# Attention terms that wait one by one, and another order of VectorE's last instructions, in a graph-attention and layernorm kernel

## Chip, cores and metric

The kernel runs on one core of a Trainium2 chip. The metric is the device time of one execution in microseconds. The names of the engines are those of the profile: PE is TensorE (its weight loads are PEld), DVE is VectorE, ACT is ScalarE, POOL is GpSimd, and SP is SyncE, which issues all DMAs here.

## What is computed

Inputs are x (128 elements of 128 x 512, float32), an adjacency of 128 x 128 for each element, and three weights of 512 x 512. For each element:

```python
output = x @ weight; q = x @ wq; k = x @ wk
alpha = q @ k.T
alpha = maximum(alpha, 0) * (adj != 0)
alpha = softmax(alpha, axis=1)     # over the batch's first node index
result = layernorm(x + alpha @ output)
```

The layernorm has no scale and no shift of its own, and eps is 1e-5.

## The kernel before

**Products in three terms.** Every float32 operand of a matmul is split into a high part (rounded to fp32r by an ACT copy) and a low part (the rest, by a subtraction on DVE or POOL). A product is then the sum of high x high, high x low and low x high, three matmuls into one PSUM tile. So an operand is complete only when its `_lo` tile is written, and the `_lo` tile is always written after the `_hi` tile.

**Staging.** 128 elements are handled in 32 groups of 4 (`PACK`), and the groups in 17 units: unit 0 holds group 0, units 1 to 15 two groups (8 elements) each, unit 16 the last group. At the head of a unit PE runs 14 `product`s (two j, seven k each, in the order 1, 6, 7, 5, 4, 3, 2), which make the unit's q from x (or from sums and differences of blocks of x, `t_hi` and `t_lo`). DVE adds them up (`sum_u2` to `sum_c11`), ACT and POOL and DVE split the sums into `moving_hi` and `moving_lo`. Then come the unit's elements. For each element E, PE runs `left(E)` and `right(E)` (12 matmuls of 384 and 12 of 256 columns, which make v = x @ weight and the scores in `vs_psum`) and, one element behind, `attend(E - 1)` (3 matmuls of 512 columns into `out_psum`). The attention of a unit's last element stands among the next unit's products, right behind product k=6 of j=0.

**The chain of one element.** PE's `right(E)` releases DVE's `mask_scores` (`alpha`) and `find_max` (`neg_max`). ACT takes the exponentials, DVE inverts their sum, ACT writes `probs_hi`, DVE writes `probs_lo`. ACT copies v to `v_hi`, DVE subtracts to `v_lo`. `attend(E)` needs all four. Then DVE adds the residual, takes statistics (`statistics`, `mean_variance`, `add_eps`), POOL raises to the power -0.5 (`rstd`, `inverse_deviation`), DVE makes `shift` (`find_shift`), ACT normalises, SP stores.

**What sets the order.** Each engine's program is written out by hand; there are only semaphores between engines, and each engine takes its own instructions in order. For the change these places matter:

- `attend` (L460 to L467) waits for `probs_lo_done`, `v_lo_done` and `h_done` (the residual of two elements before, which frees the PSUM tile), and then issues its three matmuls.
- On DVE (L931 to L956) the first element of a unit has `split_v` ahead of `split_probs`; in all others `split_probs` stands ahead of `split_v`. For element e of a unit from the fifth on (e from 4, counted from 0), the order is `mask_scores(e)`, `find_shift(e-4)`, `find_max(e)`, `residual(e-2)`, `invert_sum(e)`, `statistics(e-2)`, `split_probs(e)`, `mean_variance(e-2)`, `split_v(e)`, `add_eps(e-2)`.
- On ACT (L619 to L633) the order for such an element is `normalise(e-4)`, `exponentials(e)`, `split_probs(e)`, `split_v(e)`, and then, for e of 4 and 5, `split_x` of the next unit's first group (`x_hi`), for 6 and 7 `split_t` of it (`t_hi`).
- On POOL (L734 to L748): `x_lo` of the unit's own second neighbour (L730, L731), `t_lo` (L732, L736), the `t_sum`s of the next group, then its `x_lo` at e of 4 and 5 and its `t_lo` at 6 and 7, and behind each of these the `rstd` of element e-2.
- On PE, product k=6 of j=0 waits for the first half of `t_lo`, and product k=5 of j=0 for its second half (L395 to L407).
- The last elements are drained by L959 to L971 on DVE, L634 on ACT, L749 on POOL and L333 on SP.

Of the kernel before, what the change touches and what calls it, by code (L numbers as in the profile page):

```python
# [13 lines left out]
PACK = 4  # L14
# [17 lines left out]
def graph_attention_layernorm(  # L32
# [6 lines left out]
    out: bass.AP,  # L39
):  # L40
    GROUPS, _, FREE = xT.shape
    D = w.shape[1] // (FREE // (PACK * P))
    CH = D // P
# [8 lines left out]
    def elements(u):  # L52
        return [PACK * g + e for g in UNITS[u] for e in range(PACK)]
# [6 lines left out]
    def unit_of(g):  # L60
        return (g + 1) // 2
# [5 lines left out]
    with ExitStack() as ctx:  # L67
# [5 lines left out]
        def sb(name, shape, dt):  # L73
            size = 4
            for n in shape[1:]:
                size *= n
            offset = at[0]
            at[0] += (size + 31) // 32 * 32
            return sb_at(name, shape, dt, offset)

        def psum(name, shape):
            return ctx.enter_context(nc.psum_tensor(name, shape, F32))

        def sem(name):
            return ctx.enter_context(nc.semaphore(name))
# [20 lines left out]
        v_hi = sb("v_hi", [P, 2, D], F32R)  # L106
        v_lo = sb("v_lo", [P, 2, D], F32R)
        alpha = sb("alpha", [P, 2, P], F32)
        exps = sb("exps", [P, 2, P], F32)
        probs_hi = sb("probs_hi", [P, 2, P], F32R)  # L110
        probs_lo = sb("probs_lo", [P, 2, P], F32R)
# [22 lines left out]
        out_psum = psum("out_psum", [P, 2, D])  # L134
# [54 lines left out]
        v_hi_done = sem("v_hi_done")  # L189
        v_lo_done = sem("v_lo_done")  # L190
# [4 lines left out]
        probs_hi_done = sem("probs_hi_done")  # L195
        probs_lo_done = sem("probs_lo_done")
        out_summed = sem("out_summed")
        h_done = sem("h_done")
# [10 lines left out]
        def reached(eng, semaphore, count):  # L209
            if count > 0:  # L210
                eng.wait_ge(semaphore, count)
# [127 lines left out]
        def _(pe):  # L339
# [5 lines left out]
            for i in range(CH):  # L345
                nc.tensor.matmul(m_banks[i], wqk_raw[:, 0, i * P:(i + 1) * P], wqk_raw[:, 0, D:2 * D],
                                 start=True, stop=False)
            for j in range(CH - 1):
                pe.wait_ge(wqk_lo_done, j + 1)
                for i in range(CH):  # L350
                    for n, (a, b) in enumerate(((wqk_hi, wqk_hi), (wqk_hi, wqk_lo), (wqk_lo, wqk_hi))):
                        mm = nc.tensor.matmul(m_banks[i], a[:, j, i * P:(i + 1) * P], b[:, j, D:2 * D],  # L352
                                              start=False, stop=(j == CH - 2 and n == 2))
# [104 lines left out]
                mm.then_inc(right_summed, 1)  # L458

            def attend(E):  # L460
                pe.wait_ge(probs_lo_done, E + 1)
                pe.wait_ge(v_lo_done, E + 1)
                reached(pe, h_done, E - 1)
                for n, (pr, v) in enumerate(((probs_hi, v_hi), (probs_hi, v_lo), (probs_lo, v_hi))):
                    mm = nc.tensor.matmul(out_psum[:, E % 2, :], pr[:, E % 2, :], v[:, E % 2, :],  # L465
                                          start=(n == 0), stop=(n == 2))
                mm.then_inc(out_summed, 1)  # L467

            for u in range(LAST + 1):
                here = elements(u)  # L470
                if u == 0:
                    for o in range(CH):
                        project(o)
                    pe.wait_ge(w_lo_done, CH)
                    pe.wait_ge(q0_lo_done, 1)
                    left(0)
                    pe.wait_ge(q0_lo_done, CH)
                    right(0)
                else:
                    for j in range(2):  # L480
                        for k in PRODUCTS:
                            product(u, j, k)
                            if j == 0 and k == 6:
                                attend(here[0] - 1)
                    pe.wait_ge(c11_done, nth(u, 0))
                    left(here[0])
                    right(here[0])
                for e, E in enumerate(here[1:], 1):
                    if e >= 2:
                        pe.wait_ge(v_lo_done, E - 1)  # L490
                    right(E)
                    left(E)
                    attend(E - 1)
            attend(ELEMENTS - 1)

        @block.scalar
# [256 lines left out]
        def _(dve):  # L753
# [82 lines left out]
            def residual(E):  # L836
                dve.wait_ge(rows_loaded[E % RING], 16 * (E // RING + 1))
                dve.wait_ge(out_summed, E + 1)
                nc.vector.tensor_tensor(x_rows[:, E % RING, :], out_psum[:, E % 2, :], x_rows[:, E % RING, :],
                                        ALU.add).then_inc(h_done, 1)  # L840

            def statistics(E):
                dve.wait_ge(h_done, E + 1)
                nc.vector.bn_stats(stats[:, E % COLS, :], x_rows[:, E % RING, :]).then_inc(stats_done, 1)

            def mean_variance(E):
                dve.wait_ge(stats_done, E + 1)
                nc.vector.bn_aggr(mean_var[:, E % COLS, :], stats[:, E % COLS, :]).then_inc(mean_var_done, 1)

            def add_eps(E):  # L850
                c = E % COLS
                dve.wait_ge(mean_var_done, E + 1)
                nc.vector.tensor_scalar(var_eps[:, c:c + 1], mean_var[:, c, 1:2], EPS, None, ALU.add).then_inc(var_eps_done, 1)  # L853

            def find_shift(E):
                c = E % COLS
                dve.wait_ge(rstd_done, E + 1)
                nc.vector.scalar_tensor_tensor(shift[:, c:c + 1], mean_var[:, c, 0:1], -1.0, rstd[:, c:c + 1],  # L858
                                               ALU.mult, ALU.mult).then_inc(shift_done, 1)
# [99 lines left out]
            tail = elements(LAST)  # L959
            find_shift(tail[0])  # L960
            residual(tail[2])
            statistics(tail[2])
            mean_variance(tail[2])
            add_eps(tail[2])
            find_shift(tail[1])
            residual(tail[3])
            statistics(tail[3])
            mean_variance(tail[3])
            add_eps(tail[3])
            find_shift(tail[2])  # L970
# [29 lines left out]
```

## Time and profile before

| | us |
|---|---|
| median of 3 runs | 888.25 (886.18 to 888.44) |
| the profiled execution | 888.66, of which the span is 886.8 |
| PE busy | 871.1 (98% of the span) |
| DVE busy | 720.0 (81%) |
| POOL busy | 655.9 (74%) |
| ACT busy | 495.3 (56%) |

The span is the time between the first and the last instruction that the profile shows; 1.86 us of the profiled execution lie around it. A busy time counts an engine as busy from the start to the end of each instruction. PE's ends are modelled, and its matmuls overlap, so that its progress is read from the distance between two starts, not from the length of one. A DVE or POOL instruction that is held up after its start shows a longer time than its neighbours of the same kind. PE's granted clock is at its full level over all 40 slices of the page.

### The profile page before, as it was taken

How to read it: one execution, taken by the hardware profiler on the slowest of the kernel's cores; microseconds unless marked ns; L12 is line 12 of the kernel's file. 1: busy time of each engine (PE TensorE's matmuls, PEld its weight loads, DVE VectorE, ACT ScalarE, POOL GpSimd, SP SyncE). 2: the span in 40 equal slices, each digit the busy share in tenths (PEclk: the TensorE clock that was granted, in tenths of full speed). 3: DMA queues.
4: the chain of work that ended last, by engine and by line, in shares of the span. 5: the costliest groups of instructions: out<-in, count | busy, mean ns of one | idle time of the engine just before them, and what ended most of it. 6: DMA issues, size and time to landing. Idle time of an engine off the chain costs nothing.

```text
span 886.8 us, 13884 instructions
## 1 busy us (share of the span) xinstructions
PE 871.1 (98%) x4898; PEld 784.9 (89%) x4898; DVE 720.0 (81%) x1590; ACT 495.3 (56%) x948; POOL 655.9 (74%) x481
## 2 busy tenths in 40 slices
PE   9999999999999999999999999999999999999996
PEld 5879989898898989989898898989989898898996
DVE  3887878889787888878878787887878878788775
ACT  5554655646565564654646556464664646556454
POOL 3998696877868778697877868778687786968530
PEclk9999999999999999999999999999999999999999
DMA  8151533525243351533616334252533616334141
GB/s 307 36 190 49 181 98 107 186 65 196 97 133 129 105 193 60 167 98 105 201 51 204 103 114 149 95 189 73 166 96 107 202 49 191 119 101 162 40 140 48
DMA packets 46869, 113.10 MB, mean 128 GB/s; under 512 B 5200, under 2 KB 5200, under 8 KB 42576
## 3 DMA queue, kind: packets, MB, share of 16 engines
q1 hardware_dynamic: 46800, 112.22, 38.7%
q8 instruction: 39, 0.64, 0.3%
q14 instruction: 30, 0.25, 0.1%
HBM read 78.64 MB, written 33.55 MB: 127 GB/s over the span
## 4 chain that ended last, share of the span: by engine, by line
PE 89%; DVE 5%; POOL 3%; ACT 1%; issue 1%; DMA 0%; ACTq 0%; DVEq 0%; POOLq 0%
PE vs_psum L439 26%; PE vs_psum L430 19%; PE vs_psum L455 18%; PE q_psum L430 14%; PE out_psum L465 10%; DVE probs_lo L828 2%; POOL t_sum L665 1%; DVE v_lo L833 1%; ACT v_hi L529 1%; POOL t_lo L670 1%; DVE alpha L810 1%; POOL s_lo L681 1%; POOL x_lo L641 1%; DVE neg_max L817 0%; PE out_psum L352 0%
## 5 line engine op out<-in xcount | busy, mean ns | idle before, releaser
L641 POOL TENSOR_TENSOR x_lo<-xT_raw,x_hi 128x1024 fp32r<-128x1024 f32 x62 | 149.4, 2421 | 83.8 <-ACT x_hi L502 65.1
L546 ACT ACTIVATE x_rows<-x_rows,shift,rstd 128x512 f32<-128x512 f32 x128 | 102.7, 815 | 167.6 <-DVE shift L858 163.4
L670 POOL TENSOR_TENSOR t_lo<-t_sum,t_hi 128x1024 fp32r<-128x1024 f32 x62 | 150.2, 2433 | 47.7 <-ACT t_hi L510 47.7
L439 PE MATMUL vs_psum<-moving_hi,x_hi 128*128 128x384 f32 x512 | 171.9, 336 | 0.0
L439 PE MATMUL vs_psum<-moving_hi,x_lo 128*128 128x384 f32 x512 | 171.6, 335 | 0.0
L439 PE MATMUL vs_psum<-moving_lo,x_hi 128*128 128x384 f32 x512 | 171.6, 335 | 0.0
L455 PE MATMUL vs_psum<-moving_hi,x_hi 128*128 128x256 f32 x512 | 143.9, 281 | 1.5 <-DVE moving_lo L876 1.5
L455 PE MATMUL vs_psum<-moving_hi,x_lo 128*128 128x256 f32 x512 | 144.5, 282 | 0.0
L455 PE MATMUL vs_psum<-moving_lo,x_hi 128*128 128x256 f32 x512 | 144.3, 282 | 0.0
L687 POOL TENSOR_TENSOR rstd<-var_eps,minus_half 128x1 f32<-128x1 f32 x128 | 73.7, 576 | 79.2 <-DVE var_eps L853 79.2
L676 POOL TENSOR_TENSOR moving_lo<-tmp,moving_hi 128x512 fp32r<-128x512 f32 (+1 forms) x96 | 119.4, 1267 | 11.4 <-ACT moving_hi L523 11.4
L766 DVE TENSOR_TENSOR tmp<-q_psum,tmp 128x512 f32<-128x512 f32 (+1 forms) x112 | 74.7, 672 | 42.2 <-ACT tmp L518 21.6
L828 DVE SCALAR_TENSOR_TENSOR probs_lo<-exps,inv_sum,probs_hi 128x128 fp32r<-128x128 f32 x128 | 99.4, 776 | 7.5 <-ACT probs_hi L540 7.5
L523 ACT ACTIVATE moving_hi<-tmp 128x512 fp32r<-128x512 f32 (+1 forms) x128 | 76.5, 610 | 47.8 <-DVE tmp L766 47.8
L455 PEld LDWEIGHTS vs_psum<-moving_hi,x_hi 128*128 128x128 f32 x512 | 96.9, 189 | 6.2 <-DVE moving_lo L876 1.8
L455 PEld LDWEIGHTS vs_psum<-moving_lo,x_hi 128*128 128x128 f32 x512 | 97.0, 189 | 4.4
L455 PEld LDWEIGHTS vs_psum<-moving_hi,x_lo 128*128 128x128 f32 x512 | 97.3, 190 | 0.0
L439 PEld LDWEIGHTS vs_psum<-moving_hi,x_hi 128*128 128x128 f32 x512 | 96.6, 189 | 0.6
L439 PEld LDWEIGHTS vs_psum<-moving_lo,x_hi 128*128 128x128 f32 x512 | 96.6, 189 | 0.6
L529 ACT ACTIVATE v_hi<-vs_psum 128x512 fp32r<-128x512 f32 x128 | 75.1, 587 | 38.0 <-DVE alpha L810 32.8
L439 PEld LDWEIGHTS vs_psum<-moving_hi,x_lo 128*128 128x128 f32 x512 | 96.1, 188 | 0.0
L858 DVE SCALAR_TENSOR_TENSOR shift<-mean_var,rstd 128x1 f32<-128x1 f32 x128 | 89.0, 695 | 8.5 <-POOL rstd L687 8.5
(117 smaller groups left out, 2057.6 us busy)
## 6 DMA issues: line engine op xcount, KB each, us to landing
xT_raw<-xT SPq DMA_DIRECT2D x32, 1024.0 KB, 5.7
x_rows<-rows SPq DMA_DIRECT2D x128, 256.0 KB, 3.9
y_rows<-x_rows SPq DMA_DIRECT2D x128, 256.0 KB, 2.9
adj<-adjT SPq DMA_DIRECT2D x32, 256.0 KB, 4.4
wqk_raw<-wqkT SPq DMA_DIRECT2D x4, 512.0 KB, 5.2
w_raw<-w SPq DMA_DIRECT2D x1, 1024.0 KB, 10.2
```

The lines of the kernel that those rows point to most:

```text
L430: mm = nc.tensor.matmul(to, weight(tiles, k, jj, j), operand(x, t, u, k, jj), start=(n == 0), stop=(n == 5))
L439: mm = nc.tensor.matmul(vs_psum[:, E % 2, V0:V0 + LEFT], data[:, slot, i, E % PACK, :], mov[:, i, 0:3, :], start=(n == 0), stop=(n == 3 * ...
L455: mm = nc.tensor.matmul(vs_psum[:, E % 2, V0 + LEFT:S0 + P], data[:, slot, i, E % PACK, :], mov[:, i, 3:q + 1:q - 3, :], start=(n == 0), s ...
L465: mm = nc.tensor.matmul(out_psum[:, E % 2, :], pr[:, E % 2, :], v[:, E % 2, :], start=(n == 0), stop=(n == 2))
L523: nc.scalar.activation(q_out(moving_hi, u, chunk, h), c, ACT.Copy).then_inc(c_hi_done, 1)
L529: nc.scalar.activation(v_hi[:, E % 2, :], vs_psum[:, E % 2, V0:V0 + D], ACT.Copy).then_inc(v_hi_done, 1)
L546: nc.scalar.activation(x_rows[:, E % RING, :], x_rows[:, E % RING, :], ACT.Identity, bias=shift[:, c:c + 1], scale=rstd[:, c:c + 1]).then_ ...
L641: nc.gpsimd.tensor_tensor(x_lo[:, g % 3, 2 * part:2 * part + 2, :, :], xT_raw[:, 2 * part:2 * part + 2, :, :], f32(x_hi[:, g % 3, 2 * part ...
L670: nc.gpsimd.tensor_tensor(t_part(t_lo, u, g, 2 * part), t_sum[:, 2 * part:2 * part + 2, :, :], f32(t_part(t_hi, u, g, 2 * part)), ALU.subt ...
L676: nc.gpsimd.tensor_tensor(q_out(moving_lo, u, chunk, h), c, f32(q_out(moving_hi, u, chunk, h)), ALU.subtract).then_inc(c_lo_done, 1)
L828: nc.vector.scalar_tensor_tensor(probs_lo[:, E % 2, :], exps[:, E % 2, :], inv_sum[:, c:c + 1], f32(probs_hi[:, E % 2, :]), ALU.mult, ALU. ...
L858: nc.vector.scalar_tensor_tensor(shift[:, c:c + 1], mean_var[:, c, 0:1], -1.0, rstd[:, c:c + 1], ALU.mult, ALU.mult).then_inc(shift_done, 1)
```

## The change

`attend` no longer waits for everything ahead of its first matmul. It waits for `h_done`, `v_hi_done` and `probs_hi_done` and issues high x high. For the first element of a unit it then waits for `v_lo_done` and issues `probs_hi` x `v_lo`, and then waits for `probs_lo_done` and issues `probs_lo` x `v_hi`; for all others it is the other way round. The count and the shapes of the matmuls are the same. On DVE, the instructions for the last elements come in another order.

```diff
--- before.py
+++ after.py
@@ -458,12 +458,21 @@
                 mm.then_inc(right_summed, 1)
 
             def attend(E):
+
+
+                reached(pe, h_done, E - 1)
+                out, first = out_psum[:, E % 2, :], E == elements(unit_of(E // PACK))[0]
+                pe.wait_ge(v_hi_done, E + 1)
+                pe.wait_ge(probs_hi_done, E + 1)
+                nc.tensor.matmul(out, probs_hi[:, E % 2, :], v_hi[:, E % 2, :], start=True, stop=False)
+                if first:
+                    pe.wait_ge(v_lo_done, E + 1)
+                    nc.tensor.matmul(out, probs_hi[:, E % 2, :], v_lo[:, E % 2, :], start=False, stop=False)
                 pe.wait_ge(probs_lo_done, E + 1)
-                pe.wait_ge(v_lo_done, E + 1)
-                reached(pe, h_done, E - 1)
-                for n, (pr, v) in enumerate(((probs_hi, v_hi), (probs_hi, v_lo), (probs_lo, v_hi))):
-                    mm = nc.tensor.matmul(out_psum[:, E % 2, :], pr[:, E % 2, :], v[:, E % 2, :],
-                                          start=(n == 0), stop=(n == 2))
+                mm = nc.tensor.matmul(out, probs_lo[:, E % 2, :], v_hi[:, E % 2, :], start=False, stop=first)
+                if not first:
+                    pe.wait_ge(v_lo_done, E + 1)
+                    mm = nc.tensor.matmul(out, probs_hi[:, E % 2, :], v_lo[:, E % 2, :], start=False, stop=True)
                 mm.then_inc(out_summed, 1)
 
             for u in range(LAST + 1):
@@ -959,12 +968,12 @@
             tail = elements(LAST)
             find_shift(tail[0])
             residual(tail[2])
+            find_shift(tail[1])
             statistics(tail[2])
+            residual(tail[3])
             mean_variance(tail[2])
+            statistics(tail[3])
             add_eps(tail[2])
-            find_shift(tail[1])
-            residual(tail[3])
-            statistics(tail[3])
             mean_variance(tail[3])
             add_eps(tail[3])
             find_shift(tail[2])
```

## Rows read from the trace of the kernel before

**Rows 1.** Waits: engine, line, what ended it; us in total, times, longest.
```profile
PEld out_psum L465 <- DVE probs_lo L828: 7.7, 16, 0.5
...
PEld vs_psum L430 <- issue: 6.3, 15, 2.0
```

**Rows 2.** Chain that ended last: start us, us, what, count.
```profile
871.23 2.08 PE vs_psum L439 x12
...
873.31 0.70 PE out_psum L465 x3
```

**Rows 3.** Timeline round a unit's first attention: start us, us, engine, line, out<-in, [idle].
```profile
392.92 4.76 POOL L641 TENSOR_TENSOR x_lo<-xT_raw,x_hi 128x1024 fp32r<-128x1024 f32 x2 [1.23 <-DVE moving_lo L803]
...
396.57 1.25 DVE L828 SCALAR_TENSOR_TENSOR probs_lo<-exps,inv_sum,probs_hi 128x128 fp32r<-128x128 f32 x1
...
397.39 0.34 PE L439 MATMUL vs_psum<-moving_hi,x_lo 128*128 128x384 f32 x1
...
397.88 0.50 PE L465 MATMUL out_psum<-v_hi,probs_hi 128*128 128x512 f32 x1 [0.15 <-DVE probs_lo L828]
...
398.22 0.40 PE L465 MATMUL out_psum<-v_lo,probs_hi 128*128 128x512 f32 x1
```

**Rows 4.** Timeline at that unit's end, where product k=6 starts.
```profile
422.82 2.40 POOL L670 TENSOR_TENSOR t_lo<-t_sum,t_hi 128x1024 fp32r<-128x1024 f32 x1 [2.88 <-ACT t_hi L510]
...
425.09 0.40 PE L430 MATMUL vs_psum<-x_hi,m_lo 128*128 128x512 f32 x1
...
425.34 0.19 PEld L430 LDWEIGHTS vs_psum<-t_hi,s_hi 128*128 128x128 f32 x1 [0.29 <-issue]
...
425.68 0.40 PE L430 MATMUL vs_psum<-t_lo,s_hi 128*128 128x512 f32 x1
...
428.74 0.19 PEld L430 LDWEIGHTS q_psum<-t_hi,s_hi 128*128 128x128 f32 x1
```

**Rows 5.** Timeline of DVE, ACT and POOL in the second half of that unit.
```profile
408.42 0.55 POOL L687 TENSOR_TENSOR rstd<-var_eps,minus_half 128x1 f32<-128x1 f32 x1
...
408.81 0.29 DVE L810 SCALAR_TENSOR_TENSOR alpha<-vs_psum,adj 128x128 f32<-128x128 f32 x1 [0.78 <-PE vs_psum L455]
...
408.94 1.28 POOL L665 TENSOR_TENSOR t_sum<-xT_raw,t_sum 128x512 f32<-128x512 f32 x1
...
409.02 1.22 DVE L858 SCALAR_TENSOR_TENSOR shift<-mean_var,rstd 128x1 f32<-128x1 f32 x1
...
413.49 0.15 DVE L858 SCALAR_TENSOR_TENSOR shift<-mean_var,rstd 128x1 f32<-128x1 f32 x1
...
413.62 2.40 POOL L641 TENSOR_TENSOR x_lo<-xT_raw,x_hi 128x1024 fp32r<-128x1024 f32 x1 [3.40 <-ACT x_hi L502]
...
415.42 0.58 ACT L529 ACTIVATE v_hi<-vs_psum 128x512 fp32r<-128x512 f32 x1
...
416.76 0.14 DVE L853 TENSOR_SCALAR var_eps<-mean_var 128x1 f32<-128x1 f32 x1
...
417.02 2.41 POOL L641 TENSOR_TENSOR x_lo<-xT_raw,x_hi 128x1024 fp32r<-128x1024 f32 x1 [0.44 <-ACT x_hi L502]
...
417.15 0.29 DVE L810 SCALAR_TENSOR_TENSOR alpha<-vs_psum,adj 128x128 f32<-128x128 f32 x1 [0.25 <-PE vs_psum L455]
...
417.36 2.08 DVE L858 SCALAR_TENSOR_TENSOR shift<-mean_var,rstd 128x1 f32<-128x1 f32 x1
```

**Rows 6.** Timeline of DVE and POOL, two meetings earlier in that unit.
```profile
380.18 0.55 POOL L687 TENSOR_TENSOR rstd<-var_eps,minus_half 128x1 f32<-128x1 f32 x1
...
380.26 0.15 DVE L858 SCALAR_TENSOR_TENSOR shift<-mean_var,rstd 128x1 f32<-128x1 f32 x1
...
383.38 5.09 POOL L676 TENSOR_TENSOR moving_lo<-tmp,moving_hi 128x512 fp32r<-128x512 f32 x4
...
383.39 0.14 DVE L858 SCALAR_TENSOR_TENSOR shift<-mean_var,rstd 128x1 f32<-128x1 f32 x1
```

**Rows 7.** Timeline of the kernel's end.
```profile
882.64 1.57 ACT L546 ACTIVATE x_rows<-x_rows,shift,rstd 128x512 f32<-128x512 f32 x2 [0.99 <-DVE shift L858]
```

## The prediction

> **What bounds the kernel now.** I read the waits of PE and PEld first, then the distances between PE's starts, then the timelines of all engines round each place where a distance is too long. Where nothing holds PE, its matmuls follow each other at 2.08/12 = 0.173 us (384 columns) and 0.70/3 = 0.233 us (512 columns) [rows 2]. Measured against that, two places in each two-group unit are late, and nothing between them is.
>
> The first is the attention of the unit's first element. POOL works through two `x_lo` subtractions without a gap from 392.92 to 397.68, DVE's `probs_lo` starts at 396.57 and ends only at 397.82, and PE, whose last `left` matmul started at 397.39, starts the attention at 397.88 instead of 397.56, and its second matmul 0.34 after that instead of 0.23 [rows 3]. That is 0.32 + 0.11 = 0.43 us. The 15 units from 1 to 15 all show it, with 0.43 to 0.47; the waits have 16 stops of PEld on `probs_lo`, one of them in unit 0, with 7.7 us together [rows 1].
>
> The second is product k=6 at the next unit's head. POOL's `t_lo` ends at 422.82 + 2.40 = 425.22, the weight load starts at 425.34, and from 425.09 to 425.68 two matmul steps take 0.59 instead of 0.46 [rows 4]: 0.13 us, at the heads of units 2 to 15, so 14 times (the group of 15 in [rows 1] has these and one of 2.0 us at unit 1's head). So POOL's chain ends at practically the moment at which PE needs it. This decides everything below: time that PE wins at the first place is kept only if `t_lo` is ready earlier too.
>
> **The change part by part.**
>
> *Attention, first element of a unit.* No instruction is added but waits. At 397.56 `v_hi`, `v_lo` and `probs_hi` are ready: `probs_lo` starts only after `probs_hi`, and DVE does `split_v` before it. High x high starts at 397.56, the `v_lo` term at 397.79, and the third is due at 398.03. In the stalled case a weight load at 397.88 let the next matmul but one start 0.34 later, where an undisturbed load precedes it by 0.46, so a load can come about 0.12 late for nothing. The third load would be due at 397.79 and can come at 397.88, as `probs_lo` is unchanged. So the stall goes: PE wins D = 0.43 us. Bounds: if the slack of 0.12 doesn't hold, up to 0.1 stays per unit (1.5 us in 15); satisfied waits cost nothing visible, since `attend` with its three waits stands at the undisturbed distance elsewhere, and at the most 0.03 each (two more in 128 attentions, 7.7 us as the far bound, which I don't take, as the nearest rows, the undisturbed 0.233 right behind three waits [rows 2], say zero).
>
> *Attention, the other elements.* Their parts are all there before PE comes, but for the last element of all. Zero.
>
> *Does `t_lo` follow?* I go through the chain behind the first attention, with PE D = 0.43 earlier. Up to element 3 of the unit DVE and ACT don't wait for PE in a way that matters; POOL's order is fixed by its own work. Then, with before's times in brackets:
>
> - `alpha(4)` waits for PE (408.81, after 0.78 of idle time [rows 5]), so it comes at 408.38. `shift(0)` follows at 408.59 (409.02). Before, it came 0.08 after POOL had started a `t_sum` (408.94) and stood until that ended, 1.22 us. Now it meets the small `rstd` (408.42 to 408.97). Such a meeting doesn't hold it: at 380.26 a `shift` ran in 0.15, 0.08 into an `rstd` [rows 6], and so in all 16 of its kind. So it ends at 408.74 instead of 410.24, and DVE and ACT win 1.5 us, far more than D.
> - From an unhindered `shift` to ACT's `v_hi` it is 1.93, from `v_hi` to POOL's next big operation 1.60 (413.49, 415.42, 417.02 [rows 5]). So `v_hi(4)` comes at 410.52 and `x_lo` starts at 412.13 (413.62).
> - `alpha(5)` waits for PE: one element (4.21) before 417.15, less D, 412.51. `shift(1)` at 412.71 is now behind `x_lo` and stands until 414.54 (before it slipped in at 413.49, 0.13 ahead of POOL). This gives 0.9 us less than before's lead: `v_hi(5)` 416.31 (415.42), second `x_lo` 417.92 (417.02).
> - `alpha(6)` no longer waits for PE (before: 0.25 idle, then a `shift` at 417.36 that stood 2.08 us). `shift(2)` comes at `v_hi(5)` + 1.48 = 417.79, 0.13 ahead of POOL, and slips in, as 413.49 did. `v_hi(6)` follows at 417.79 + 1.93 = 419.72 (before: 422.82 - 1.61 = 421.21), and the first half of `t_lo` at 421.33 (422.82), done at 423.73. PE wants its weight load at 425.34 - 0.24 - 0.43 = 424.67. So k=6 finds it ready with 0.9 us to spare.
> - `probs_lo(6)` is held by the second `x_lo` until 420.47, just as `probs_lo(5)` was held by the first before. `add_eps` then comes, as there, 1.34 after `v_hi` (416.76 against 415.42 [rows 5]), `alpha` 0.06 and `shift(3)` 0.26 after it: `v_hi(6)` + 1.60 = 421.32, and POOL starts `t_lo` at 421.33. This is a tie. In the 15 meetings of a `shift` within 0.02 of a POOL start (one is 383.39 against 383.38 [rows 6]) it ran in 0.14 or 0.15 every time; from 0.07 on it was always held by a large operation. I take it that it slips in. Then the second half of `t_lo` runs 424.86 to 427.26, and k=5 wants it at 428.24.
>
> So PE waits nowhere, and also the 0.13 at k=6 goes. Sum: 15 x 0.445 = 6.7 us and 14 x 0.135 = 1.9 us, together 8.6 us.
>
> *Unit 0.* Its attentions have two stalls, but at unit 1's head PE waits 2.0 us for `t_lo` [rows 1], whose chain there runs on POOL and DVE. What PE wins it waits there. Zero, between 0 and 0.7 us of gain.
>
> *DVE's order at the end.* The last `left` releases ACT and DVE, and the new `attend` ends about 0.5 us sooner, but DVE was the later one, with a backlog since `v_lo(127)`. In the new order the last residual and its statistics come some 0.4 sooner, as DVE no longer waits for its own last result before each of them. But `add_eps(126)` now stands behind `statistics(127)`, 1.1 us later, so its `rstd` is ready only when before `shift(126)` came out of its place behind `add_eps(127)`. ACT's two last normalisations run back to back, 1.57 us from 882.64, and were released by that `shift` [rows 7]; I work the new `shift(126)` out to be 0.03 earlier (statistics 126 + 0.60 + 0.65 + 0.09 + 0.62 to `add_eps(126)`, and 0.8 from there over POOL). ACT sets the end: gain 0.03, between -0.1 and +0.2.
>
> Together 888.66 - 8.6 = 880.0 for the profiled execution. That lies 0.4 above the median shown, 888.25, so 879.6 there. With 0.3 for residues of the third load I predict 880.0.
>
> **The rivals.**
>
> *A: a `shift` falls behind `t_lo`, and the kernel gets slower.* The tie at 421.32 goes to POOL. Then `shift(3)` stands until 423.74, `v_hi(7)` comes at 425.5, and the second half of `t_lo` runs 427.12 to 429.52. The weight load of k=5 was 3.40 behind that of k=6 (425.34 and 428.74 [rows 4]); undisturbed it may come at 428.24 and now comes at 429.64: 1.40 us lost, against 0.57 won. In all 14 units: 19.6 - 8.6 = 11.0 slower, 899.3. It breaks even if the tie is lost in 0.57/1.40 = 41% of the units. For it: 0.01 us decides. Against it: the 15 meetings above.
> By the Trainium skill ("SBUF — State Buffer", Who interferes with whom) the one of DVE and POOL that issues first has the shared port for its whole instruction and "the other fully blocks"; the trace agrees, with `shift` at 2.08 us instead of 0.15. It is the reason why an earlier PE can cost time.
>
> *B: the chain of POOL keeps its time.* By the same section a DVE instruction with two SBUF inputs, as `shift` has, contends with every POOL operation that reads SBUF, `rstd` included; the 16 meetings at 0.15 us speak against it. As a mechanism of this kernel: `shift(0)` is held through `rstd` and then through the `t_sum` behind it, until 410.24 as before, the later steps win nothing, `t_lo` ends at 425.22 and PE waits 0.43 more at k=6. All that is won at 397.56 is given back: 888.2, with only a partial gain (to 885) if some of the later steps move.
>
> *C: half the gain.* The third load comes too late by 0.1 and k=6 or k=5 keep 0.1 to 0.2 each: 0.3 x 15 = 4.5 less, 884.
>
> **How the numbers follow.** Forecast 0.52 (878.8 to 882); C 0.12 (882 to 885.5); B 0.15 (885 to 888.7, two thirds of it within 0.3%); A, in all or in part, 0.21 (888 to 901, a tenth of it within 0.3%). 0.3% (2.7 us) is about what a measurement of this kernel tells from no change. Faster (below 885.6) is the forecast, C and a third of B: 0.69. Within: two thirds of B and a tenth of A, 0.12. Slower (above 890.9): the rest of A, 0.19. The range of 8 in 10 goes from 878.5 to 891.0; what it leaves out is nearly all of A's slower part.
>
> **What would show it.** In the changed kernel's timeline the first attention of a unit has its three matmuls 0.23 apart, right behind `left`; PEld has no stops of 0.3 before k=6; the `shift` at e=4 takes 0.15, the one at e=5 about 1.8, those at e=6 and e=7 0.15; a unit lasts 52.8 us instead of 53.4. If `shift` at e=7 takes 2.4, A holds, and PEld stops before k=5. If the one at e=4 is held past 410 and k=6 has stops of 0.7, B holds. The tail from the last `left` to the end keeps its length. The forecast is wrong if a unit lasts over 53.1.

## The result and the profile after

The changed kernel takes 877.54 us (median of 6 runs, 876.69 to 879.24) against 887.88 (median of 6, 886.18 to 888.44). The ratio is 0.9888, with a 95% interval of 0.9875 to 0.9902: 1.1% faster. The forecast was 880.0 us with a range from 878.5 to 891.0. The direction and the way were as forecast; the size was not, and the time lies 1.0 us below the range.

The profiled execution took 879.24 us, its span 877.4. First the page: the busy time of each engine and the start of the chain that ended last.

```profile
PE 864.6 (99%) x4898; PEld 787.3 (90%) x4898; DVE 706.0 (80%) x1590; ACT 497.8 (57%) x948; POOL 655.7 (75%) x481
...
PE 95%; POOL 4%; DMA 0%; DVE 0%; ACT 0%; issue 0%; ACTq 0%; POOLq 0%
```

PE is busy 99% of the span instead of 98%, and the chain of work that ended last lies on PE for 95% of the span (89% before). The waits of PE and of its weight loads (engine, line, what ended them: us in total, times, longest) answer to [rows 1]:

```profile
PE vs_psum L430 <- POOL t_lo L679: 2.1, 1, 2.1
...
PE vs_psum L455 <- DVE moving_lo L885: 1.5, 1, 1.5
...
PEld vs_psum L430 <- issue: 2.5, 1, 2.5
...
PEld out_psum L475 <- DVE v_lo L842: 0.8, 2, 0.4
```

The 16 stops on `probs_lo` are gone, and of the 15 stops ahead of product k=6 there is one left, at unit 1's head. Round the first attention of unit 7 the timeline (start us, us, engine, line, operation) reads as follows, against [rows 3]:

```profile
392.97 1.19 DVE L837 SCALAR_TENSOR_TENSOR probs_lo<-exps,inv_sum,probs_hi 128x128 fp32r<-128x128 f32 x1
...
393.79 0.34 PE L439 MATMUL vs_psum<-moving_hi,x_lo 128*128 128x384 f32 x1
...
393.96 0.39 PE L467 MATMUL out_psum<-v_hi,probs_hi 128*128 128x512 f32 x1
...
394.19 0.40 PE L470 MATMUL out_psum<-v_lo,probs_hi 128*128 128x512 f32 x1
...
394.42 0.40 PE L472 MATMUL out_psum<-v_hi,probs_lo 128*128 128x512 f32 x1
```

`probs_lo` is held by POOL (it has begun, and stands until POOL's operation ends) about as long as before, 1.19 us, and ends at 394.16. That is after the first matmul has started and 0.03 before the second; the third, the only one that needs `probs_lo`, starts at 394.42. The starts are 0.17, 0.23 and 0.23 apart, which is the undisturbed distance of [rows 2].

The chain to `t_lo`, in the same unit's second half, against [rows 5]:

```profile
404.76 0.55 POOL L696 TENSOR_TENSOR rstd<-var_eps,minus_half 128x1 f32<-128x1 f32 x1
...
404.78 0.29 DVE L819 SCALAR_TENSOR_TENSOR alpha<-vs_psum,adj 128x128 f32<-128x128 f32 x1 [0.41 <-PE vs_psum L455]
...
404.99 0.15 DVE L867 SCALAR_TENSOR_TENSOR shift<-mean_var,rstd 128x1 f32<-128x1 f32 x1
...
408.51 2.40 POOL L650 TENSOR_TENSOR x_lo<-xT_raw,x_hi 128x1024 fp32r<-128x1024 f32 x1 [1.95 <-ACT x_hi L511]
...
409.12 1.81 DVE L867 SCALAR_TENSOR_TENSOR shift<-mean_var,rstd 128x1 f32<-128x1 f32 x1
...
414.17 0.15 DVE L867 SCALAR_TENSOR_TENSOR shift<-mean_var,rstd 128x1 f32<-128x1 f32 x1
...
414.30 2.42 POOL L650 TENSOR_TENSOR x_lo<-xT_raw,x_hi 128x1024 fp32r<-128x1024 f32 x1 [2.88 <-ACT x_hi L511]
...
417.70 2.44 POOL L679 TENSOR_TENSOR t_lo<-t_sum,t_hi 128x1024 fp32r<-128x1024 f32 x1 [0.42 <-ACT t_hi L519]
...
417.72 0.14 DVE L867 SCALAR_TENSOR_TENSOR shift<-mean_var,rstd 128x1 f32<-128x1 f32 x1
...
421.06 0.19 PEld L430 LDWEIGHTS vs_psum<-t_hi,s_hi 128*128 128x128 f32 x1
```

The four `shift`s of units 1 to 14, e=4 to e=7, were 1.2, 0.15, 2.1, 0.15 us long before. They are 0.15, 1.81, 0.15, 0.14 now, in all 14 units. The first half of `t_lo` ends at 417.70 + 2.44 = 420.14, and PE's load for k=6 comes at 421.06 with no idle time: 0.92 us to spare.

From PE's starts, by stretch, mean of units 2 to 15 (a unit from its first product to the next unit's; the products k=1 and k=6 of j=0):

| stretch | matmuls | before | after | difference |
|---|---|---|---|---|
| products k=1, k=6 | 12 | 2.905 | 2.743 | -0.163 |
| the other products | 72 | 16.344 | 16.320 | -0.024 |
| `left` ahead of the first attention, with the wait behind it | 12 | 2.425 | 2.087 | -0.338 |
| the first attention | 3 | 0.802 | 0.697 | -0.105 |
| `left` of the next element, with the wait behind it | 12 | 2.110 | 2.087 | -0.023 |
| all other stretches together | 189 | 28.823 | 28.808 | -0.015 |
| a unit | 300 | 53.41 | 52.74 | -0.67 |

And the difference of the two profiled spans, 886.8 to 877.4: start of the kernel to the first `right` +0.47, the rest of unit 0 -0.49, unit 1 +0.07, units 2 to 15 14 x -0.668 = -9.35, unit 16 and the end -0.11; together -9.41.

### The profile page after: what moved, and what is told of

Read it like the earlier page. It is cut to its first block, busy times and chain, and to the rows that moved or that the text cites. A ratio compares the mean times of both kernels' runs of the same rounds, so it can differ in the third digit from the quotient of the medians.

```text
span 877.4 us, 13884 instructions
## 1 busy us (share of the span) xinstructions
PE 864.6 (99%) x4898; PEld 787.3 (90%) x4898; DVE 706.0 (80%) x1590; ACT 497.8 (57%) x948; POOL 655.7 (75%) x481
## 4 chain that ended last, share of the span: by engine, by line
PE 95%; POOL 4%; DMA 0%; DVE 0%; ACT 0%; issue 0%; ACTq 0%; POOLq 0%
PE vs_psum L439 29%; PE vs_psum L455 20%; PE vs_psum L430 19%; PE q_psum L430 14%; PE out_psum L472 3%; PE out_psum L467 3%; PE out_psum L475 3%; POOL t_sum L674 1%; POOL t_lo L679 1%; POOL s_lo L690 1%; POOL x_lo L650 1%; PE out_psum L352 0%; PE q_psum L352 0%; DMA wqk_raw<-wqkT 0%; PE q_psum L346 0%; PE out_psum L470 0%
## 5 line engine op out<-in xcount | busy, mean ns | idle before, releaser
L837 DVE SCALAR_TENSOR_TENSOR probs_lo<-exps,inv_sum,probs_hi 128x128 fp32r<-128x128 f32 x128 | 102.1, 798 | 7.5 <-ACT probs_hi L549 7.5
L842 DVE TENSOR_TENSOR v_lo<-vs_psum,v_hi 128x512 fp32r<-128x512 f32 x128 | 86.5, 676 | 9.7 <-ACT v_hi L538 8.8
```

Source lines behind the costliest of these rows:

```text
L837: nc.vector.scalar_tensor_tensor(probs_lo[:, E % 2, :], exps[:, E % 2, :], inv_sum[:, c:c + 1], f32(probs_hi[:, E % 2, :]), ALU.mult, ALU. ...
L842: nc.vector.tensor_tensor(v_lo[:, E % 2, :], vs_psum[:, E % 2, V0:V0 + D], f32(v_hi[:, E % 2, :]), ALU.subtract).then_inc(v_lo_done, 1)
```

## The experiments

The theory: the gain is PE's stop at each first attention, and the second stop, at the next unit's head, goes because the moved `shift`s make the chain to `t_lo` shorter. The rivals: a part comes from DVE's order at the end or from the other attentions; or the two stops have nothing to do with each other. The excess over the forecast and the coupling are what the runs are to tell apart. "Unit" is the mean length of units 2 to 15 in each run's trace.

| run | time, us (median) | ratio to before (95%) | unit |
|---|---|---|---|
| before | 887.6 to 889.1 | 1 | 53.41 |
| changed kernel | 877.54 | 0.9888 (0.9875 to 0.9902) | 52.74 |
| e1_attention_alone | 878.41 | 0.9888 (0.9875 to 0.9902) | 52.74 |
| e2_end_order_alone | 888.34 | 0.9999 (0.9989 to 1.001) | 53.38 |
| e3_latest_not_last | 880.18 | 0.9906 (0.9891 to 0.992) | 52.88 |
| e4_first_elements_only | 878.75 | 0.9892 (0.9879 to 0.9905) | 52.74 |
| e5_tie_lost | 900.65 | 1.013 (1.0113 to 1.0147) | 54.38 |
| e6_chain_held | 892.41 | 1.004 (1.0025 to 1.0055) | 53.73 |
| e7_one_hold | 890.97 | 1.0023 (1.0012 to 1.0035) | 53.65 |
| e8_unit_zero | 878.0 | 0.9878 (0.9863 to 0.9892) | 52.74 |
| e9_shift_one_input | 879.08 | 0.9908 (0.9894 to 0.9922) | 52.74 |
| e10_old_attention_one_input | 884.38 | 0.9964 (0.9953 to 0.9976) | 53.12 |
| e11_unit_zero_one_input | 878.09 | 0.9894 (0.9878 to 0.9909) | 52.74 |

### Each part alone

```diff
# e1: the changed kernel, with the old lines at the end of DVE's program
             tail = elements(LAST)
             find_shift(tail[0])
             residual(tail[2])
-            find_shift(tail[1])
             statistics(tail[2])
...
# e2: the kernel before, with the new lines there
```

> The attention's split waits with DVE's old order at the end. Theory 1 (all of the gain is PE's: about 0.45 us at each unit's first attention and 0.2 us at products k=6 and k=5): 9.3 us faster than the kernel before, a unit lasts 52.74 us, and the end differs from the changed kernel's by under 0.2 us. Theory 2 (the part of the gain beyond the forecast came from DVE's order at the end): only about 8.3 us faster, and the end 0.5 to 1 us longer than in the changed kernel.

> DVE's new order at the end with the old attention. Theory 1: within 0.2 us of the kernel before, units of 53.4 us as before, ACT's last two normalisations start at most 0.1 us sooner. Theory 2: 0.7 to 1 us faster.

e1 has the whole gain, with units of 52.74 us, and e2 has none. From the last unit's first product to the end of the span it is 35.63 us before, 35.52 after, 35.64 in e1 and 35.53 in e2. So the order at the end is worth 0.1 us. The timeline of e2 shows where (ACT's last two normalisations), against [rows 7]:

```profile
882.58 1.52 ACT L546 ACTIVATE x_rows<-x_rows,shift,rstd 128x512 f32<-128x512 f32 x2 [1.98 <-DVE shift L858]
```

They start 0.06 sooner and take 0.05 less. DVE is done with its last `add_eps` at 882.07 instead of 882.54, but ACT still has both normalisations left. The rival that puts a part of the gain on DVE's order at the end falls.

### The order of the terms

```diff
# e3: which elements take the v_lo term second
-                out, first = out_psum[:, E % 2, :], E == elements(unit_of(E // PACK))[0]
+                out, first = out_psum[:, E % 2, :], E != elements(unit_of(E // PACK))[0]
# e4: the elements other than a unit's first
+                if not first:
+                    pe.wait_ge(probs_lo_done, E + 1)
+                    pe.wait_ge(v_lo_done, E + 1)
                 pe.wait_ge(v_hi_done, E + 1)
...
```

In e4 all elements also issue the `v_lo` term second. For those that have waited for everything before their first matmul, no term waits any more, in whatever order.

> Split waits, but the two low terms change places: a unit's first attention waits for probs_lo before its second matmul, all others wait for v_lo before theirs. If the order of the terms matters and not only the early first matmul: at a unit's first attention probs_lo comes at 397.82 on the clock of before and its load was due at 397.68, less a slack of 0.12, so about 0.1 to 0.2 us of the 0.45 stay per unit, and this one is 1.5 to 3 us slower than the changed kernel (6.5 to 8 us faster than before). If only the early first matmul matters, it equals the changed kernel (9.3 us faster than before).

> Only a unit's first attention has split waits; all others wait for everything ahead of their first matmul, as before. Theory 1: only the last element of all and unit 0 had a wait there, and both are covered by others, so it is equal to the changed kernel within 0.2 us (9.2 us faster than before). Rival: the split waits of the other seven elements carry a part of the 0.67 us per unit, then units last longer than 52.8 us.

In e3 a unit lasts 0.136 us more than in the changed kernel, 2.0 us in 15 units, as expected. The timeline of its first attention:

```profile
393.70 0.40 PE L467 MATMUL out_psum<-v_hi,probs_hi 128*128 128x512 f32 x1
...
393.97 0.50 PE L472 MATMUL out_psum<-v_hi,probs_lo 128*128 128x512 f32 x1
...
394.31 0.40 PE L475 MATMUL out_psum<-v_lo,probs_hi 128*128 128x512 f32 x1
```

The second matmul, now the one that needs `probs_lo`, starts 0.27 behind the first instead of 0.23, and the third 0.34 behind that: a late weight load costs 0.04 here and 0.11 at the next matmul. That is the price of 0.15 for the wrong order, against 0.44 for waiting for everything. e4 shows that the split waits of the other seven elements are worth nothing in the units 2 to 15: 52.74 us. In unit 0 they gave 0.59 us, nearly all of which PE then waited longer for `t_lo`: 2.35 us at unit 1's head in the changed kernel, 1.79 in e4.

### The coupling to the chain

```diff
# e5, in DVE's loop over the elements
                     if e >= 4:
+                        if e == 7 and u < LAST - 1:
+                            dve.wait_ge(t_lo_done, 2 * (2 * u + 1) + 1)
                         find_shift(here[e - 4])
# e6 instead of that; e7 has the first of these two waits only
+                        if e == 4 and 0 < u < LAST - 1:
+                            dve.wait_ge(t_sum_done, 4 * (2 * u + 2))
+                        if e == 6 and 0 < u < LAST - 1:
+                            dve.wait_ge(x_lo_done, 2 * (2 * u + 1) + 2)
```

> The changed kernel, but in the last element of units 1 to 14 DVE waits for the first half of t_lo before find_shift, so the near-tie that the shift won by 0.01 us is lost on purpose. Theory 1 (the port that DVE and POOL share couples PE to that shift; rival A's mechanism): PEld stops before product k=5 for 1.4 us per unit, a unit lasts 54.1 to 54.2 us, 14 x 1.4 = 19.6 us slower than the changed kernel, about 10 us slower than the kernel before. If t_lo has more slack than worked out, a unit stays near 52.8 us.

> The changed kernel, but the shift at e=4 waits for the last t_sum and the shift at e=6 for the second x_lo, the places where both stood in the kernel before. Theory 1 (the gain at the first attention is kept only because the chain to t_lo shortens): the stop before product k=6 grows from 0.17 to about 0.6 us, a unit lasts 53.4 us and the whole is within 1 us of the kernel before, though PE's first attentions stay without a stop. Rival (the two stalls are independent): units of 52.74 us, or 52.95 if k=6 keeps its old stop.

> The changed kernel with only the shift at e=4 held behind the last t_sum, as before. By the rows of before the shift at e=6 then meets the second x_lo in a tie (417.02 against 417.02 on the clock of before), as alpha of e=6 is no longer late. Theory 1 with the tie won (as in the 14 other ties): t_lo is still over 1 us early, units of 52.74 us, equal to the changed kernel. Rival B (that first shift carries the whole gain): units of 53.4 us, as the kernel before.

e5: PE's first attentions have no stop, and yet the kernel is 1.3% slower than before. A unit lasts 1.63 us more than in the changed kernel (1.4 was expected). The waits say where:

```profile
PE q_psum L430 <- POOL t_lo L679: 12.4, 14, 0.9
...
PEld q_psum L430 <- POOL t_lo L679: 18.0, 14, 1.3
```

There are 14 stops of 1.3 us of the weight load ahead of k=5, for the second half of `t_lo`; by PE's starts these cost 1.12 us, and the late `v_lo` and `probs_lo` of the unit's last element another 0.43 in its attention and right behind it. This is the mechanism of rival A, caused on purpose, at 1.63 us a unit instead of the 1.40 of its sum. By an estimate from e6 below, 0.18 of the difference is that a `shift` made to wait for a semaphore ends later than one that POOL holds.

e6: with two `shift`s put back behind POOL, where they stood before, the twelve matmuls of k=1 and k=6 take 0.95 us more than undisturbed, against 0.16 in the kernel before. The timeline of unit 4 (the idle time ahead of each `shift`, and what ended it):

```profile
249.97 1.29 POOL L674 TENSOR_TENSOR t_sum<-xT_raw,t_sum 128x512 f32<-128x512 f32 x1
...
251.29 0.16 DVE L867 SCALAR_TENSOR_TENSOR shift<-mean_var,rstd 128x1 f32<-128x1 f32 x1 [1.62 <-POOL t_sum L674]
...
258.31 2.39 POOL L650 TENSOR_TENSOR x_lo<-xT_raw,x_hi 128x1024 fp32r<-128x1024 f32 x1 [0.51 <-ACT x_hi L511]
...
260.74 0.16 DVE L867 SCALAR_TENSOR_TENSOR shift<-mean_var,rstd 128x1 f32<-128x1 f32 x1 [2.42 <-POOL x_lo L650]
```

The gain at the first attention, 0.44 us, comes back as a wait for `t_lo`: a unit isn't shorter than before. It is even 0.32 us longer, and the expectation (53.4) missed that. A `shift` that waits for a semaphore starts 0.03 to 0.04 us after POOL's end and takes 0.16 (258.31 + 2.39 = 260.70 against 260.90), while one that POOL holds was done 0.02 after POOL's end (before: 409.02 + 1.22 against 408.94 + 1.28 [rows 5]). Two of them are 0.36 us, which is about the 0.32; that this is its cause is worked out, and no run tests it alone. The rival that takes the two stops as independent falls.

e7: only the first `shift` held. Theory 1 expected the tie at e=6 won and the changed kernel's time; rival B expected 53.4. Neither is what came. The tie at e=6 was won in all 14 units (the `shift` starts between 0.06 us ahead of POOL and 0.01 behind it, and takes 0.14 or 0.15), and the kernel is still slower than before, with 53.65 us per unit. One element further on, in unit 7:

```profile
421.79 2.41 POOL L679 TENSOR_TENSOR t_lo<-t_sum,t_hi 128x1024 fp32r<-128x1024 f32 x1 [0.54 <-ACT t_hi L519]
...
421.95 0.29 DVE L819 SCALAR_TENSOR_TENSOR alpha<-vs_psum,adj 128x128 f32<-128x128 f32 x1 [0.39 <-PE vs_psum L455]
...
422.15 2.05 DVE L867 SCALAR_TENSOR_TENSOR shift<-mean_var,rstd 128x1 f32<-128x1 f32 x1
...
427.59 2.38 POOL L679 TENSOR_TENSOR t_lo<-t_sum,t_hi 128x1024 fp32r<-128x1024 f32 x1 [2.89 <-ACT t_hi L519]
...
430.12 0.47 PE L430 MATMUL q_psum<-t_hi,s_hi 128*128 128x512 f32 x1 [0.65 <-POOL t_lo L679]
```

With two `shift`s free in a row the chain was now ahead of PE: `alpha(7)` had to wait for PE (0.39 us), POOL had begun `t_lo` at 421.79, and `shift(3)` at 422.15 stood 2.05 us behind it. So `t_lo`'s second half started at 427.59, and PE stopped ahead of k=5 (430.12). That is rival A again, and nobody forced it: it came because the chain was too early for PE, not too late. In the changed kernel the same `shift` starts between 0.01 us ahead of POOL's start and 0.02 behind it (here 417.72 against 417.70), and gets in in 14 units of 14.

One more thing lies in e7's trace, and it isn't the chain's. Its unit 1 lasts 56.71 us, against 55.07 before and 55.14 in the changed kernel:

```profile
50.40:53.70 3.30, 3.30 (x9) 2.56 (x8) 2.77 (x4) 1.25 (x2) 2.51 (x2) 0.50 0.48 194
```

This row of a stretch has 0.50 as PE's granted clock (the third number from the end of the row), the level of 1.2 GHz instead of 2.4, and matmuls of 512 columns start 0.43 us apart there instead of 0.23. Ahead of it PE had stood for `t_lo`, with 2.5 us between two starts (47.14 and 49.64); the changed kernel's trace has the same stop and no such stretch behind it. So about 1.6 us of this one execution belong to the clock. The comparison of the units 2 to 15 isn't touched by it, and theirs is the 0.24 us that e7 is slower than before in each unit.

### Without the collisions

```diff
# e9: the changed kernel; e10: the kernel before
-                nc.vector.scalar_tensor_tensor(shift[:, c:c + 1], mean_var[:, c, 0:1], -1.0, rstd[:, c:c + 1],
-                                               ALU.mult, ALU.mult).then_inc(shift_done, 1)
+                nc.vector.tensor_scalar(shift[:, c:c + 1], mean_var[:, c, 0:1], rstd[:, c:c + 1], -1.0,
+                                        ALU.mult, ALU.mult).then_inc(shift_done, 1)
```

> The changed kernel with find_shift written as a tensor_scalar (mean times rstd, rstd as a per-partition scalar, times -1), instead of a scalar_tensor_tensor with two tensors. Theory 1 says that a shift that POOL can't hold makes the chain to t_lo shorter still, and that PE, which has no stop left there, gains nothing: units of 52.74 us, within 0.3 us of the changed kernel; all shifts at 0.16 us or less. If this form is held too, shifts of 1.8 us stay at e=5. Rival: the earlier chain meets POOL in other places and costs 0.8 to 1.4 us per unit, as in the two kernels with held shifts.

> The kernel before with only that other form of find_shift; the attention waits for everything, as before. Theory 1: the first attention keeps its stop of 0.43 to 0.47 us (it comes from probs_lo, not from a shift), but t_lo is over 1.5 us earlier, so the 0.20 us at products k=6 and k=5 go: units of 53.2 us, 2.8 us faster than the kernel before. If k=6 was late for another reason, units stay at 53.41 us.

In this form no `shift` is held. All 128 in e9's trace take 0.20 to 0.22 us, 57 of them begun inside a large operation of POOL (over 0.02 us behind its start), as here at e=5 of unit 7:

```profile
407.58 2.40 POOL L650 TENSOR_TENSOR x_lo<-xT_raw,x_hi 128x1024 fp32r<-128x1024 f32 x1 [2.00 <-ACT x_hi L511]
...
408.13 0.20 DVE L867 TENSOR_SCALAR shift<-mean_var,rstd 128x1 f32<-128x1 f32 x1
```

The changed kernel gains nothing by it (52.74 us), since PE had no stop left. Since no `shift` is held there, its units don't rest on who comes first in a tie; by time the two can't be told apart.

e10 separates the two stops. The old attention keeps the first, and the second is gone:

```profile
PEld out_psum L465 <- DVE probs_lo L828: 6.5, 16, 0.4
...
PEld vs_psum L430 <- issue: 2.1, 1, 2.1
```

A unit lasts 53.12 us, 0.29 less than before. The stop at the first attention is 0.37 there (0.26 + 0.11) instead of 0.44, since `probs_lo` of the first element ended 0.38 us after the start of the last `left` matmul instead of 0.46; k=6 and k=5 gave the other 0.2.

### Unit 0

```diff
# e8, on ACT and POOL in unit 0; e11 is e8 with e9's shift
                         split_x(2, 1)
-                    if u == 0 and e > 1:
-                        split_t(2, e - 2)
+                        split_t(2, 0)
+                        split_t(2, 1)
...
                     split_x(2, 0)
-                    split_x(2, 1)
                     split_t(2, 0)
-                    inverse_deviation(here[0])
+                    split_x(2, 1)
                     split_t(2, 1)
+                    inverse_deviation(here[0])
```

> The changed kernel with another order in unit 0: ACT makes both halves of group 2's t_hi right behind its x_hi, and POOL takes x_lo, t_lo, x_lo, t_lo instead of x_lo, x_lo, t_lo, rstd, t_lo. The stop of 2.3 us before product k=6 at unit 1's head goes, 0 to 0.8 us of it comes back before k=5: 1.5 to 2.3 us faster than the changed kernel. Rival: the later x_lo holds back the load of group 3, and unit 1 or 2 loses it again.

> The other order in unit 0 together with the other form of find_shift. In the run with the other order alone, the stop before k=6 at unit 1's head went, but PE then stopped 1.3 us for probs_lo and v_lo of unit 0's last element, and 0.5 us at unit 2's... first attention, so 0.4 us was left of 2.3. The shift doesn't touch the first of these. Theory: 0.4 to 0.9 us faster than the changed kernel, units of 52.74 us.

The stop of 2.35 us at unit 1's head goes, but PE then waits 0.73 and 0.44 us in the attention of unit 0's last element, whose `probs_lo` is held by the second `x_lo` (2.28 us, from 49.37 on), and 0.52 us in unit 1's first attention. Unit 1 lasts 54.71 us instead of 55.14: 0.4 us of an expected 1.5 or more. e11 is the same (54.79). By time neither can be told from the changed kernel, so no run found a version that beats it.

## Why the prediction was right or wrong

The way from the first attention to `t_lo` came out as forecast. The step that failed is a term of the sum, the second place, which was put at 0.135 us and measured 0.20.

- **The first attention, 0.445 us in 15 units.** Right: 0.338 + 0.105 = 0.44 by PE's starts. The slack of 0.12 us for a late weight load was hardly called on: the third load came 0.03 us late, not 0.09, because `probs_lo` did move against PE, to 0.38 us after the start of the last `left` matmul from 0.46. e3, where the load came 0.27 us late and 0.15 was lost, bears the slack out.
- **Does `t_lo` follow?** Right, step by step: the `shift`s at e=4 to e=7 came out 0.15, 1.81, 0.15, 0.14 us long, as forecast. `t_lo` has 0.92 us to spare against a forecast of 0.9. The tie at e=7 was won, by up to 0.02 us after POOL's start; the forecast had 0.01 before it. That it would be a tie was worked out. That it would fall inside the 0.02 us that get in, and not 0.04 later, is more than a sum of a dozen durations can promise, and the 15 meetings that the prediction leaned on were all of another kind (`moving_lo` right behind a `t_sum`, with no idle time on POOL, as in [rows 6]), while POOL comes to this `t_lo` after 0.42 us of idle time. In this the forecast was also lucky. e5, e6 and e7 show that this step could have failed, and what that costs.
- **The second place, "0.13 us" at k=6, 14 times.** This term was mis-sized, and it is the step that failed. It was read off the two matmul steps on either side of the late weight load, in one unit. In the mean of the 14 units these two steps lost 0.14, and the matmuls right behind them, 0.231 to 0.234 us apart where the changed kernel has 0.227, another 0.02: 0.163 over the 12 matmuls of k=1 and k=6. A further 0.024 us lay mostly round the start of k=5, whose load the prediction had just in time. That makes 0.19, and 0.20 with the last element's attention between them, instead of 0.135: 0.9 us in 14 units. Some 0.02 us more lay in `left` ahead of the attention of the unit's second element. Together a unit won 0.668 us instead of 0.58, that is 1.2 us in 14 units.
- **The residue of 0.3 us for the third load**, added to the sum, wasn't there: the three matmuls of the first attention take 0.697 us, the undisturbed 0.70 of [rows 2].
- **Unit 0, zero.** Right: it won 0.49 us, and unit 1's head waited 0.46 us longer.
- **DVE's order at the end, 0.03 us, between -0.1 and 0.2.** 0.1 in e1 against the changed kernel; ACT sets the end, as forecast.
- **The range.** Its lower end lay only 1.1 us below the sum (879.6 on the scale of the median shown). Of the 2.5 us between the forecast and 877.54, 1.2 are the mis-sized stops and 0.3 the residue. Of the rest, 0.4 is that the kernel before has a median of 887.88 in this comparison and 888.25 in the rows that the prediction had, and about 0.5 that the medians lie 10.3 us apart and the two traces, behind the start-up, 9.9 (0.49 - 0.07 + 9.35 + 0.11). The profiled execution of the changed kernel, 879.24, lies inside the range. So the mis-sized stops and the residue bring 880.0 to 878.5, the edge of the range, and the scatter took the median over it.
- **What the scatter is.** In the profiled executions of the thirteen kernels the first product of unit 1 starts anywhere between 45.5 and 48.7 us (two of them have another order in unit 0), while the units from 2 on repeat to some hundredths. The first `right` starts between 31.1 and 33.9 us, and this goes with the time at which the trace's record of PE's full granted clock begins: 4.4 us with the earliest (e11), 6.0 with 31.6 (e7), 9.4 with 33.4 (before), 10.4 with 33.9 (the changed kernel). Over all thirteen, a start of that record 1 us later goes with a first `right` 0.47 us later. What sets the time of the clock no run here shows, and only the profiled executions have a trace; the 17 executions of the kernel before in the first set of runs lie between 885.99 and 889.91.

## What to carry to other kernels

Where a sum of partial products waits for several parts, issue the first term on the first parts and put the latest part last; but only at the places where a part is late at all, here one attention in eight. Before counting the gain, look for the next engine that is just in time at the end of the stretch: here 0.44 us per unit were kept only because another chain got shorter by the same shift in time, and the same edit with one DVE instruction landing elsewhere was 1.3% slower than no edit (e5). An engine that gets ahead isn't safe either: in e7 a chain that ran early made the same collision. Where instructions of two engines can hold each other up and come within hundredths of a microsecond, take the collision out (another form of the instruction, e9) rather than count on the order. And size a stop by the whole stretch of matmuls round it, over all of its repetitions, not by the two steps at its centre.

## What the runs showed of the hardware

- A DVE `scalar_tensor_tensor` of 128x1 with two tensors in SBUF started up to 0.02 us after a large POOL operation ran in 0.14 or 0.15 us (16 cases before, all at `moving_lo`; 30 in the changed kernel, 14 of them at `t_lo`), and from 0.06 us on it was held, by `x_lo`, `t_lo` or `t_sum`, until 0.01 to 0.03 us past POOL's end (43 and 29 cases). A `tensor_scalar` of the same sizes, with the second operand as a per-partition scalar, was never held (0.20 us, 57 cases inside such operations).
- The small `rstd` operation of POOL (0.55 us) didn't hold a `shift` in any case: 17 in the trace of before, 32 in the changed kernel's, among them the 14 at e=4 (404.99, 0.23 us into the one at 404.76). The Trainium skill ("SBUF — State Buffer", Who interferes with whom) has a DVE instruction with two SBUF inputs contend with any POOL instruction that reads SBUF; here the measurement decides, and it was so only for the large ones.
- A held instruction is cheaper than a waiting one: done 0.02 us after POOL's end when held ([rows 5]), 0.20 when it waits for POOL's semaphore (e6).
- A weight load that comes too late costs twice: 0.27 us late, it cost 0.04 us at its own matmul and 0.11 at the next (e3), 0.34 instead of 0.23 from start to start.
- In one trace of thirteen (e7) PE's granted clock fell to 0.50 for some 3 us in mid-kernel, right behind a stop of PE of 2.5 us; 512-column matmuls were then 0.43 us apart instead of 0.23, and the unit took 1.6 us longer. Five other traces, the changed kernel's among them, have the same stop and no such stretch.
